# A routed graph and expert block: four routed buffers, f16 row transposes, f16 down products in ten shared tiles

**Trace summary.** One profiled execution on the slowest core, in us unless ns is written; L12 is line 12 of the kernel. 1 busy time (PEld: TensorE's weight loads), 2 busy tenths in 40 slices (PEclk: granted clock), 3 DMA queues, 4 the chain that ended last, 5 costly groups with the idle time before them and its releaser, 6 DMA issues.

```text
span 742.9 us, 16853 instructions
## 1 busy us (share of the span) xinstructions
PE 562.2 (76%) x4737; PEld 397.9 (54%) x4738; DVE 466.3 (63%) x1068; ACT 314.7 (42%) x654; POOL 388.9 (52%) x309
## 2 busy tenths in 40 slices
PE   5768869993657335877999998989938777777771
PEld 3423324441224222755777887878836665666661
DVE  4977987746979787445810366676625656665660
ACT  4521134325956223344444366666624333343320
POOL 4325994003742431770474056666651867677775
PEclk9979879997995557999999999999977999999995
DMA  7911154106000000221184566566414666665643
GB/s 275 315 48 58 65 161 161 50 0 254 0 0 0 2 0 9 71 82 33 50 255 106 124 165 156 148 166 154 133 53 100 102 91 92 94 96 87 97 48 28
DMA packets 120568, 72.98 MB, mean 98 GB/s; under 512 B 53406, under 2 KB 112976, under 8 KB 120530
## 3 DMA queue, kind: packets, MB, share of 16 engines
q1 hardware_dynamic: 103506, 54.32, 27.8%
q0 software_dynamic: 17024, 18.24, 12.8%
HBM read 28.99 MB, written 35.20 MB: 86 GB/s over the span
## 4 chain that ended last, share of the span: by engine, by line
PE 39%; issue 20%; DVE 14%; POOL 6%; ACT 3%; DMA 1%; DVEq 0%; ACTq 0%; POOLq 0%; SPq 0%
PE bank L1226 10%; PE bank L1225 9%; PE bank L1368 9%; PE bank L1227 8%; DVE misc L1190 2%; DVE region L1176 2%; DVE region L975 2%; POOL misc L517 2%; PE bank L1412 2%; DVE st L939 2%; POOL result L549 1%; DVE xres L934 1%; ACT region L709 1%; POOL rstd L465 1%; PE bank L1323 1%
## 5 line engine op out<-in xcount | busy, mean ns | idle before, releaser
L1225 PE MATMUL bank<-region 128*128 (+2 forms) x1128 | 282.5, 268 | 43.6 <-issue 14.6
L1226 PE MATMUL bank<-region 128*128 (+2 forms) x1128 | 285.0, 267 | 0.0
L1227 PE MATMUL bank<-region 128*128 (+2 forms) x1128 | 283.0, 265 | 0.0
L709 ACT ACTIVATE region<-bank,vec 128x256 f32<-128x256 f32 x312 | 127.2, 480 | 160.9 <-PE bank L1227 156.3
L549 POOL DMA_INDIRECT result<-misc x78 | 123.0, 1577 | 62.3 <-DVE misc L1190 48.6
L1225 PEld LDWEIGHTS bank<-region 128*128 128x128 f16 (+1 forms) x1128 | 111.4, 99 | 79.9 <-issue 51.1
L1226 PEld LDWEIGHTS bank<-region 128*128 128x128 f16 (+1 forms) x1128 | 111.6, 99 | 32.1 <-issue 3.8
L1176 DVE CAST region<-region 128x512 f16<-128x512 f32 x156 | 66.9, 429 | 98.3 <-PE bank L1227 76.1
L1227 PEld LDWEIGHTS bank<-region 128*128 128x128 f16 (+1 forms) x1128 | 112.2, 99 | 29.1 <-issue 3.7
L1181 DVE TENSOR_TENSOR region<-region 128x512 f16<-128x512 f32 x156 | 108.3, 694 | 17.2 <-DVE region L1176 1.4
L540 POOL DMA_INDIRECT second_rows<-misc x78 | 80.4, 1031 | 70.9 <-ACT misc L719 50.8
(11 more groups left out here) (199 smaller groups left out, 783.4 us busy)
## 6 DMA issues: line engine op xcount, KB each, us to landing
misc<-first_rows SPq DMA_DIRECT2D x39, 136.0 KB, 2.3
misc<-second_rows SPq DMA_DIRECT2D x39, 136.0 KB, 2.4
weights_cut<-wprep SPq DMA_DIRECT2D x9, 512.0 KB, 3.0
region<-in_adj SPq DMA_DIRECT2D x8, 512.0 KB, 7.8
xres<-in_x SPq DMA_DIRECT2D x8, 512.0 KB, 7.6
region<-weights_cut SPq DMA_DIRECT2D x1, 4096.0 KB, 14.2
result<-xres SPq DMA_DIRECT2D x16, 256.0 KB, 2.6
second_rows<-trash SPq DMA_DIRECT2D x15, 264.0 KB
```

The source lines that it names most:

```text
L709: nc.scalar.activation(h32[:, 2 * T * u + c * TR:2 * T * u + (c + 1) * TR], bank[2 * u + pair][:, c % 2 * TR:(c % 2 + 1) * TR], ACT.Gelu, ...
L1225: mm(o, lh, rh, start=start, stop=False)
L1226: mm(o, lh, rl, start=False, stop=False)
L1227: return mm(o, ll, rh, start=False, stop=stop)
```

**Old kernel.**

- median of three runs: 744.98 us (744.89 to 746.3)
- profiled execution: 744.82 us, span 742.9 us
- mean granted TensorE clock: 0.904
- TensorE busy: 562.2 us (76%), weight loads 397.9 us
- VectorE busy: 466.3 us (63%)
- ScalarE busy: 314.7 us (42%)
- GpSimd busy: 388.9 us (52%)

**Task.**

```python
x = x + gnn(layernorm(x), adj, ...)          # adjacency product, two linear maps, two batch norms
# on layernorm(x):
shared = gelu(x @ W1s + b1s) @ W2s + b2s     # 128 -> 512 -> 128
rw = softmax(x @ Wr); topw, topi = top_k(rw, 2); topw = topw / sum(topw)
h = gelu(einsum('bsd,edf->bsef', x, W1p) + b1p)      # 8 experts, 128 -> 512 -> 128
priv = einsum('bsef,efd->bsed', h, W2p) + b2p
x = x + shared + einsum('bsed,bse->bsd', priv, mask) # mask: topw of the two chosen experts
```

**Change tried.** Three parts. (1) Rows: VectorE makes all low parts (`pay_low`). TensorE transposes the two f16 parts of the payload instead of the fp32 rows, eight transposes per tile into one bank, and ScalarE copies both at once (`turned`); `rows_low` and the GpSimd cuts are gone. (2) Shared: tiles 0 to WHOLE - 1 = 5 keep the fp32 down (`whole_down`, bank 4 alone) and stand in the queues from the third row tile of the first half on; tiles 6 to 15 apply Gelu twice, to fp32 and to f16, VectorE subtracts (`shared_low`), and the down is three f16 products (`parted_down`). The shared weights are loaded with the experts' in one DMA; W2s in fp32 has its own place and semaphore. (3) Routed: `hb_hi` and `hb_lo` have four buffers, and the results go to banks 4 to 7, with the waits moved by two tiles. The diff, cut to its core:

```diff
...
+WHOLE = 6
...
+        hb_hi = [fh[:, 2048 * u:2048 * u + 1024] for u in range(RING4)]
+        hb_lo = [fh[:, 2048 * u + 1024:2048 * u + 2048] for u in range(RING4)]
...
-            for tl in range(HT):
-                pay_low(pool.tensor_tensor, pool, 0, tl)
...
-                pool.wait_ge(y_out, i + 1 + RING)
+                pool.wait_ge(y_out, i + 1 + RING4)
...
-            act.sem_inc(y_out, RING)
+            act.sem_inc(y_out, RING4)
...
+            def turned(t):
...
+                both = r2h.rearrange("p (s n) -> p s n", s=2)[:, :, t * T:(t + 1) * T]
+                nc.scalar.activation(both, bank[5 + t % 2][:, :].bitcast(f16).rearrange("p (s n) -> p s n", s=2), ACT.Copy).then_inc(xt_out, 1)
...
+            def gelus_parted(u, t):
+                act.wait_ge(down_done, t + 1)
+                for c in range(FC):
+                    act.wait_ge(up_done, FC * t + c + 1)
+                    act.wait_ge(lo_done, FC * (t - WHOLE) + c + 1)
+                    for o in (h32, h_hi[u]):
+                        ins = nc.scalar.activation(o[:, c * T:(c + 1) * T], bank[c][:, :], ACT.Gelu,
+                                                   bias=vec[:, VEC["b1s"][0] + c:VEC["b1s"][0] + c + 1], scale=1.0 / WSCALE)
+                    ins.then_inc(gelu_done, 1)
...
+            for t in range(HT):
+                pay_high(t)
+                if t >= 1:
+                    turned(t - 1)
+                if t in (3, 4):
+                    gelus_whole(0, (2 * t - 6, 2 * t - 5))
+            turned(HT - 1)
+            exponentials(0)
+            gelus_whole(1)
+            pay_high(HT)
+            gelus_whole(2)
+            for t in range(HT, NT):
+                if t > HT:
+                    pay_high(t)
+                    turned(t - 1)
+                if t in (HT + 1, HT + 2):
+                    gelus_whole(3, (2 * (t - HT) - 2, 2 * (t - HT) - 1))
+            turned(NT - 1)
+            gelus_whole(4)
             exponentials(1)
-            with act.Fori(HT // 4 + 1, NT // 2) as i:
+            gelus_whole(5)
+            with act.Fori(WHOLE // 2, NT // 2) as i:
                 for u in range(2):
-                    gelus_shared(u, 2 * i + u)
+                    gelus_parted(u, 2 * i + u)
 
...
-            v.sem_inc(lo_done, 2 * FC)
-            for ring in (c_lo, x2_done, xt_l, lg_out, ffn_out):
...
-            def rows_low(b_, t):
-                v.wait_ge(xt_h, t + 1)
-                tt(xt_lo[:, t * T:(t + 1) * T], b_[:, :], xt_hi[:, t * T:(t + 1) * T], ALU.subtract).then_inc(xt_l, 1)
...
+            def pay_low(t):
+                hi, lo = pay_parts(t)
+                v.wait_ge(pay_h, t + 1)
+                tt(lo, four(scratch[t % 2]), hi, ALU.subtract).then_inc(pay_l, 1)
...
+            def shared_low(u, t, c):
+                v.wait_ge(gelu_done, FC * (t + 1) + c + 1)
+                tt(h_lo[u][:, c * T:(c + 1) * T], h32[:, c * T:(c + 1) * T], h_hi[u][:, c * T:(c + 1) * T],
+                   ALU.subtract).then_inc(lo_done, 1)
...
+            rows_out(0)
+            rows_out(1)
+            for t in range(HT):
+                pay_low(t)
+                if t + 2 < HT:
+                    rows_out(t + 2)
+                if t >= 1:
+                    logits_out(t - 1)
+            shared_out(4, 0)
+            logits_out(HT - 1)
+            choose(0)
             v.wait_ge(pool_pow, BATCH + 5)
-            rows_out(1, 0)
-            pay_low(tt, v, 1, 0)
-
+            rows_out(HT)
+            rows_out(HT + 1)
             weigh(0)
+            shared_out(4, 1)
...
             bases(0)
             place(0)
-            for t in range(HT // 2):
-                for k in range(2):
-                    rows_in_shared(2 * t + k)
-                shared_out(t % 2, t)
-
...
+            for t in range(HT, NT):
+                pay_low(t)
+                if t + 2 < NT:
+                    rows_out(t + 2)
+                if t > HT:
+                    logits_out(t - 1)
+            shared_out(4, 3)
+            logits_out(NT - 1)
             choose(1)
-            shared_out(0, HT // 2)
+            weigh(1)
+            shared_out(4, 4)
             take_ranks(1)
-            weigh(1)
             bases(1)
             place(1)
-            shared_out(1, HT // 2 + 1)
+            shared_out(4, 5)
+            for c in range(FC):
+                shared_low(0, WHOLE, c)
+            shared_step(0, WHOLE)
             make_tables()
             v.wait_ge(b2p_loaded, 16)
             cut_bias(b2p_raw, b2p_hi, b2p_cut, b2p_full).then_inc(bias_cut, 1)
-            with v.Fori(HT // 4 + 1, NT // 2 - 1) as i:
+            shared_step(1, WHOLE + 1)
...
-                    v.wait_ge(down_done, NT + g + 1)
+                    v.wait_ge(down_done, NT + g - 1)
...
+            def rows_t(t):
+                pe.wait_ge(pay_l, t + 1)
+                if t >= 2:
+                    pe.wait_ge(xt_out, t - 1)
+                o = bank[5 + t % 2][:, :].bitcast(f16)
                 for j in range(BT):
-                    ins = transpose(b_[:, j * P:(j + 1) * P], scratch[t % 2][:, j * P:(j + 1) * P], ident[:, :])
+                    for k, part in enumerate(pay_parts(t)):
+                        ins = transpose(o[:, k * T + j * P:k * T + (j + 1) * P], part[:, j, :], ident16)
...
+            def parted_down(u, t):
+                pe.wait_ge(lo_done, FC * (t - WHOLE + 2))
                 pe.wait_ge(ffn_out, t + 1)
...
+                        l = tuple(h[:, c * T + j * P:c * T + (j + 1) * P] for h in (h_hi[u], h_lo[u]))
+                        a, b_ = SW + W2S + c * D, SW + W2L + c * D
+                        ins = three_pass(bank[4 + u][:, j * D:(j + 1) * D], l, (wall[:, a:a + D], wall[:, b_:b_ + D]),
+                                         False, c == FC - 1)
...
+            pe.wait_ge(wall_loaded, 16)
+            for t in range(HT):
+                rows_t(t)
+                if t >= 1:
+                    logits(t - 1)
+                if t in (2, 3):
+                    shared_up(0, (2 * t - 4, 2 * t - 3))
+                if t >= 4:
+                    whole_down(0, (t - 4,))
+            logits(HT - 1)
+            shared_up(1)
+            whole_down(1, (0, 1))
+            ranks(0)
+            whole_down(1, (2, 3))
+            shared_up(2)
+            whole_down(2)
             pe.wait_ge(ranks_out, 1)
-            rows_t(1, bank[6], 0, 1)
-            for t in range(HT // 2):
-                for k in range(2):
-                    tl = 2 * t + k
-                    shared_up(t + 1, (2 * k, 2 * k + 1))
-                    logits(bank[7], HT + tl, HT + tl + RING)
-                    if tl + 1 < HT:
-                        rows_t(1, bank[6], tl + 1, HT + tl + 1 + RING)
-                shared_down(t % 2, t)
-            shared_up(HT // 2 + 1)
+            for t in range(HT, NT):
+                rows_t(t)
+                if t > HT:
+                    logits(t - 1)
+                if t in (HT, HT + 1):
+                    shared_up(3, (2 * (t - HT), 2 * (t - HT) + 1))
+                elif t < HT + 6:
+                    whole_down(3, (t - HT - 2,))
+                else:
+                    shared_up(4, (2 * (t - HT) - 12, 2 * (t - HT) - 11))
+            logits(NT - 1)
+            whole_down(4)
             pe.wait_ge(lg_out, NT + RING)
             ranks(1)
-            shared_down(0, HT // 2)
-            with pe.Fori(HT // 4, NT // 2 - 1) as i:
+            shared_up(5)
+            whole_down(5)
+            shared_up(WHOLE)
+            shared_up(WHOLE + 1)
+            pe.wait_ge(ffn_out, WHOLE + RING)
+            parted_down(0, WHOLE)
+            with pe.Fori(WHOLE // 2, NT // 2 - 1) as i:
                 for u in range(2):
                     shared_up(2 * i + u + 2)
-                    shared_down(1 - u, 2 * i + u + 1)
...
-            def routed_down(g, u, e):
-                pe.wait_ge(lo_done, FC * (g + 3))
...
-                    o = bank[4 + u][:, j * D:(j + 1) * D]
+                    o = bank[4 + r][:, j * D:(j + 1) * D]
...
```

189 lines of the change are left out of this document (79 added, 110 removed).

**Forecast.** Each stage had its own limit: VectorE in routing, TensorE in shared tiles, TensorE's waits for VectorE's sums in phase 1. Span 742.9 - 22.1 - 0 - 20.0 = 700.8, with 1.92 outside it 702.7 us; range 694 to 718.

**Effect.** New time over old: 0.940, so faster.

The changed kernel takes 700.86 us (median, 699.54 to 701.46) against 745.64 us beside it, a ratio of 0.940 with a 95% interval of 0.938 to 0.942. The forecast was 702.7. The profiled execution took 700.73 us, its span is 699.0.

What follows compares the result with a forecast made beforehand.

Steps and rivals of the forecast that it cites:

- Term 1: First half's rows and routing: 26.2 us against 25.4, so later by 1 us (-3 to +8).
- Term 2: Second half's rows: the second choice starts 22 us earlier (14 to 25), at 314.8 instead of 336.6.
- Term 3: Shared tiles 4 to 15: two-part tiles at 5.65 us instead of 6.60; routed stage at 397.4, gain 22.1 us (14 to 28).
- the rival of a slow issue: Two-part down: products 0.089 us apart make it 4.6 instead of 2.9 us; 17 us more, 8.5 if half; chance 0.05.
- Term 4: Before the routed stage: padding stores, loads and GpSimd's dispatch stay hidden, dispatch over at 374 with 13 us to spare.
- Term 5: Routed phase 0: the four buffers and banks change nothing (-4 to +2 us), as TensorE waits at the loop's edge alone.
- Term 6: Routed phase 1: four banks end TensorE's waits, GpSimd's 3.73 us per tile sets the pace; gain 20 us (13 to 21).
- the rival: Phase 1: GpSimd's additions grow under a busier VectorE, by a third of a cut each; 18 us more, 721; chance 0.01.
- GpSimd starves: Phase 1: late loads and loop edges leave GpSimd short of work; 4.0 us per tile, 10.5 more, 713.2; chance 0.13.
- four buffers release nothing: Phase 1 keeps 4.22 us per tile, VectorE's order still tying sum to down; 20 us more, 723; chance 0.03.
- a ScalarE that sets 6.2 us per tile: Two-part shared tiles: ScalarE sets the pace at 6.2 us for ten tiles; 5.5 us more, 708.2; chance 0.15.
- cold rows: First half's rows and routing: TensorE stays at the low clock, tiles 0 to 2 late; 8 us more, 710.7; chance 0.10.

**Why the prediction was right, and where it was not.**

The total was 1.8 us off, yet four of its terms (1, 2, 5 and 6) were off by more. That they cancelled is luck.

- *Term 1, rows and routing of the first half.* **Missed, by size:** 8 tiles at 2.4 us plus 7 us of pieces made 26.2; they took 271.07 - 248.65 = 22.4. Tiles follow each other in 1.7 to 2.2 us where nothing of the shared tile stands between; 2.4 was 2.0 plus a margin that no row asked for, and the low clock of the earlier trace rows did not last, so the pairs of shared chunks fitted: 0.97 now, as the stretch shows (its columns are those of the earlier trace rows). Behind the choice 18.0 us, forecast 18.15. The stage began 1.24 us late, already at GpSimd's inverse root at 237.12 (235.89 before), ahead of anything that the change touches in that stage. The profiled executions of the runs above begin it anywhere from 246.51 to 248.96, so 1.24 us is what executions differ by.
- *Term 2.* **Missed in the same way:** 19.2 + 22.0 = 41.2 us from choice to choice, measured 307.54 - 271.07 = 36.5. The second choice came 29.1 us sooner, forecast 21.8.

The stretch of term 1, of the changed kernel:

```profile
260.00:280.00 20.00, 16.48 (x194) 12.91 (x192) 14.86 (x43) 14.92 (x21) 0.00 (x0) 0.97 0.06 15
```

- *Term 3.* 82.6 us from the choice to the routed stage, measured 83.7; 5.65 us per tile, measured 5.49. The sum held, but I did not draw what it says: it was 82.9 before, so the two-part tiles bring nothing behind VectorE's 9.9 us, as the run with fp32 tiles showed. Groups of 13 products follow each other in 0.72 us in the changed kernel too (the bias products of L1394 at 389.04 and 389.76), 0.055 us per product, so the rival of a slow issue is out. The 81 ns per product of the Trainium skill, TensorE: Matmul & The Clock Gate, Back-to-back issue gap, do not hold here.
- *Term 4.* Padding over at 382.9, forecast 384. **The dispatch missed:** "over at 374, hidden with 13 us to spare" was 379.3, at 1.09 us each in the mean and not 0.99; the first routed load was at 383.75, and with the tables spread, where it waited for the dispatch alone, at 381.84. The cover was 2 us thick.
- *Term 5.* Forecast 0 (-4 to +2), measured -3.2, of which 1.0 was forecast in term 6. The number is inside the bounds, but the reason given for the lower one, the slow group of the loop's edges, is not it: from the first routed product to the end of the last transfer of phase 0 it is 132.2 us and was 132.4 (not the 127 of "What would show it"), and the other 3.0 us lie between that transfer and the first addition, 17.8 us instead of 20.8. The changed kernel with two banks and two buffers has 134.1 and 18.8 us, 152.9 in all, where the kernels with four of either have 149.6 to 151.4 (the one with spread tables, which waits for its first rows, apart). So the buffers give some 2 us here; where the rest comes from stays open.
- *Term 6.* The circle and its opening came as forecast: no bias product waits for the sum, and the additions stand back to back. **Missed: "the rows say that it stays".** 39 x 3.73 = 145.6 us were 152.0. I compared one addition beside a busy VectorE with one beside an idle one; what counts is which of them starts first, and before, where VectorE stood behind the circle, 6 additions of 78 took over 1.60 us, against 46 after. One of the 6 stood unread in the earlier trace rows, the first addition, 1.82 us at 572.65; the line of VectorE below, from the kernel before, was running as it started. I gave the rival 0.01 and priced it at 18 us on a third of every cut; it was right in kind and cost 6.4.

```profile
572.31 0.69 DVE L1181 TENSOR_TENSOR region<-region 128x512 f16<-128x512 f32 x1
```

Earlier rows gave 6.2 us more than forecast for the routed start, phase 0 another 3.2 less a forecast 1.0, and phase 1 gave 6.4 less: 6.2 + 2.2 - 6.4, less 0.1 of the tail, is 1.9, the distance from 700.8 to 699.0 but for rounding. Of the rivals, "GpSimd starves" is out (no gap), "four buffers release nothing" too, and so are a ScalarE that sets 6.2 us per tile (5.49), cold rows (granted 0.97 from 260 to 280 us) and the low clock in the two-part tiles (granted 0.94 from 350 to 380 us).

**What to carry to other kernels.**

Where two waits tie a later step to an earlier one through an engine's order, find the whole circle and open it once, at the cheaper buffer. Where GpSimd issues transfers on the path, let VectorE's operations beside it read a bank: here the same cuts, read from a bank, made the dispatch 7.3 us shorter and the kernel 6.6 us faster; in phase 1, where the cast went to ScalarE as well, it was a further 4.6. And a faster tile is worth only what the work queued ahead of it and the next transfer allow: look how thick the cover of each is, by the mean that its instructions will have in the busier stage, not the one that they had.

**What the hardware showed unexpectedly.**

A cast or a two-input operation of VectorE on SBUF alone holds up an indirect transfer of GpSimd that starts after it, for nearly its remaining time (up to 0.49 us in phase 1, 2.66 us at four cuts in a row). The same cut with one input in a bank costs 0.00 to 0.04 us, a reduction with one SBUF input nothing, and in the run without casts a cut that started after the addition nothing; nor was such a cut itself held up. TensorE's granted clock was 0.71 in the 6 us around and after waits of 2.04 and 3.00 us for its operands; the kernel with the hidden values of the shared tiles in their bank, where TensorE waits 1.3 us at most between 382 and 400 us, has 1.00 in the same 6 us.
